# A four-layer graph network: the last layer's edges in tiles sorted by node, its keys and values projected in an earlier layer

## The chip, the cores and the metric

The kernel runs on one core of one Trainium2 chip. The metric is the device time of one execution in microseconds (us), median of three runs. A core has five engines that run their own instruction streams and meet at semaphores: PE (TensorE, matrix products), DVE (VectorE), ACT (ScalarE), POOL (GpSimd, which here only issues the indirect gathers) and SP (SyncE, which issues the plain transfers).

## What is computed

Four graph layers on 6,250 nodes of 128 features and 206,250 directed edges (self loops among them), each of the form x = x + layer(relu(layernorm(x))). Layer 0 is a graph attention in both directions (two passes over the edges), layer 1 a sum over neighbours, layer 2 a graph attention again. Layer 3 is an attention whose keys and values come from two arrays of edge features, one row of 128 per edge:

```python
def _L3_gnn_ref(q_nodes, k_edges, v_edges, edge_index, Wq, bq, Wk, bk, Wv, bv, Wo, bo):
    dst = edge_index[0]
    q = (q_nodes @ Wq.T + bq).reshape(n, HEADS, DH)          # 8 heads of 16
    k = (k_edges @ Wk.T + bk).reshape(e, HEADS, DH)
    v = (v_edges @ Wv.T + bv).reshape(e, HEADS, DH)
    score = jnp.einsum('ehd,ehd->eh', q[dst], k) * SCALE
    m = jax.ops.segment_max(score, dst, num_segments=n)
    ex = jnp.exp(score - m[dst])
    s = jax.ops.segment_sum(ex, dst, num_segments=n)
    w = ex / (s[dst] + 1e-16)
    aggr = jax.ops.segment_sum((v * w[..., None]).reshape(e, DIM), dst, num_segments=n)
    return aggr @ Wo.T + bo
```

The node by which layer 3 collects is `edge_index[0]`, the source; layers 1 and 2 and the first pass of layer 0 collect by the target, the second pass of layer 0 by the source.

## The kernel before

**Buckets.** Nodes lie in 49 blocks of 128. `bucket_edges` runs twice, with the target (names `t_`) and then with the source (`s_`) as key, each in 26 passes, and puts every edge into the bucket of its key's block, in units of four slots that POOL scatters to DRAM (`target_quads`, `source_quads`). A tile is 128 slots, a group G = 4 tiles (512 slots) of one block, and there are NG = 464 groups. `unpack` (`ut_`, `us_`) then turns the units into a table of slots in DRAM, four words for each: the node's place in its block as a number, the other node's row, and for the source order the edge's number (`by_target`, `by_source`). Each later pass over the edges loads that table first (`e_slot`), in pieces of 64 bytes.

**Passes over the edges.** One loop over the 464 groups each, unrolled by U = 4 (by 8 where a pass says so): `gat_edges` for `e0f_`, `e0b_` and layer 2, `sum_edges` for layer 1, `attention_edges` for layer 3. Names of the trace lose their digits, so that `e_...` stands for a buffer of layer 1, 2 or 3; line and time tell which. In `gat_edges`, POOL gathers rows of a node table (L635), ACT makes one-hot rows from distances (L655), DVE takes maxima (L754) and the logits `za`, `zb` (L780, L783). In `sum_edges`, POOL gathers the neighbours' rows, four indirect transfers a group into a ring of four (L1181); DVE makes a one-hot of the slots' places (L1216); PE multiplies it with the rows (L1206); and DVE adds the 128x128 sum to the block's accumulator (L1231), after it has loaded the block's number into a register. SP has nothing to do there after the table of slots.

**Layer 3.** `attention_edges` does for each group: POOL gathers four tiles of key features and four of value features (L1504). PE turns the tiles of both (L1578, L1593) and the one-hot (L1586), ACT copies them out of PSUM (L1527 to L1537), PE multiplies by the turned weights `att_wk` (L1600) and `att_wv` (L1608), and ACT copies keys and values (L1543, L1547). DVE copies the block's queries into `e_query` (L1689), PE spreads them on the slots (L1617), DVE multiplies with the keys (L1694) and sums over each head (L1698). For the maximum of every node and head, PE spreads the scores of one head at a time over 128x512 (L1628, four transposes with a broadcast operand for each of 8 heads), and DVE adds a matrix that is 0 on a slot's own node and very low elsewhere (`e_far`, L1533) and reduces it along the row (L1706, 8 a group). DVE then makes the new shift (L1717 to L1725), PE looks it up for the slots (L1636), DVE subtracts (L1731), ACT takes the exponential (L1557), DVE scales the values (L1736), PE adds up by node (L1642), and DVE rescales the accumulator and adds (L1743, L1746). The order on each engine is the one written in `group`: the spreads of the next group's heads alternate with the other steps of PE, and the maxima with those of DVE.

```python
                    between = {0: key_rows, 1: turn, 2: value_rows, 3: project_keys, 5: ask}
                    for h in range(H3):
                        if near:
                            spread(k + 1, r1, h)
                        if later and h in between:
                            between[h](k + 2, r2)
                        if h == 4:
                            add_up(k, r)
```

## Time and profile before

| | us |
|---|---|
| median of 3 runs | 20370.99 (20363.73 to 20375.41) |
| the profiled execution | 20359.46 |
| its span in the trace | 20357.4 |
| both bucket stages, with `unpack` | 0 to 2615 |
| layer 0, pass `e0f_` | 2829 to 5570 |
| layer 0, pass `e0b_` | 5762 to 8312 |
| layer 1, `sum_edges` | 8440 to 11030 |
| layer 2, pass | 11194 to 14017 |
| layer 3, `attention_edges` | 14232 to 20300 |

Between the passes lie short stages of node work (projections, layernorms) and, ahead of each pass, the load of its table of slots. Over the span PE is busy 65%, DVE 70%, ACT 34% and POOL 59% of the time; but these are means over stages that differ, so a stage is read by itself: which engine works most of it, at which granted clock, and how much of the DMA engines is used. The clock of a window is given as a share of 2.4 GHz, so that 0.50 is the lower of the two levels, 1.2 GHz. In a timeline the number in brackets is how long the engine had been idle, and what it waited for; a row marked x8 is eight instructions in a row (a product of 128x128 in f32 is two instructions on PE, a transpose one). "issue" is idle time for which the trace shows nothing that was waited for.

### The profile page before, as it was taken

How to read it: one execution, taken by the hardware profiler on the slowest of the kernel's cores; microseconds unless marked ns; L12 is line 12 of the kernel's file. 1: busy time of each engine (PE TensorE's matmuls, PEld its weight loads, DVE VectorE, ACT ScalarE, POOL GpSimd, SP SyncE). 2: the span in 40 equal slices, each digit the busy share in tenths (PEclk: the TensorE clock that was granted, in tenths of full speed). 3: DMA queues.
4: the chain of work that ended last, by engine and by line, in shares of the span. 5: the costliest groups of instructions: out<-in, count | busy, mean ns of one | idle time of the engine just before them, and what ended most of it. 6: DMA issues, size and time to landing. Idle time of an engine off the chain costs nothing. (4 is left out here: it accounts for less than half of the span.)

```text
span 20357.4 us, 371770 instructions
## 1 busy us (share of the span) xinstructions
PE 13251.8 (65%) x97628; PEld 12595.4 (62%) x97628; DVE 14339.8 (70%) x44653; ACT 6840.7 (34%) x18828; POOL 12042.8 (59%) x11989
## 2 busy tenths in 40 slices
PE   0202257777778888444444777775888888888887
PEld 0101147777667777433333777774888888888887
DVE  8979948888869999411112888885777777777775
ACT  0000125555546666100000555552333333333332
POOL 2625636666557777477771666663655565555553
PEclk8656668999879999655555898996888898898887
DMA  0000032212432222511114211114111111111114
GB/s 7 1 19 2 2 57 48 48 49 49 41 51 51 52 51 51 48 51 51 51 51 28 50 48 47 47 47 30 42 41 41 41 41 41 41 41 41 41 41 33
DMA packets 498339, 820.53 MB, mean 40 GB/s; under 512 B 281806, under 2 KB 316964, under 8 KB 497188
## 3 DMA queue, kind: packets, MB, share of 16 engines
q0 software_dynamic: 382976, 756.79, 18.1%
q1 hardware_dynamic: 114724, 58.22, 2.1%
q14 instruction: 604, 4.95, 0.1%
q8 instruction: 35, 0.57, 0.0%
HBM read 782.78 MB, written 31.46 MB: 40 GB/s over the span
## 5 line engine op out<-in xcount | busy, mean ns | idle before, releaser
L1706 DVE CUSTOM_DVE_ANT_0 e_junk<-e_spread_ps,e_far 128x512 bf16<-128x512 f32 x3712 | 2523.2, 690 | 1129.5 <-PE e_spread_ps L1628 991.8
L1504 POOL DMA_INDIRECT e_krow<-in_edge_attr,e_idx x1856 | 1803.3, 972 | 2072.4 <-PE e_row_ps L1593 1317.3
L635 POOL DMA_INDIRECT e_rows<-table,e_idx x1856 | 1842.4, 993 | 1300.0 <-issue 568.2
L1628 PE MATMUL e_spread_ps<-ident,e_score 128*128 128x128 f32 x14848 | 2498.1, 302 | 38.6 <-DVE e_gmax L1706 38.4
L635 POOL DMA_INDIRECT e0f_rows<-table,e0f_idx x1856 | 1823.9, 983 | 1140.4 <-issue 576.8
L635 POOL DMA_INDIRECT e0b_rows<-table,e0b_idx x1856 | 1849.1, 996 | 887.2 <-issue 546.2
L1181 POOL DMA_INDIRECT e_rows<-h_rows,e_idx x1856 | 1807.1, 974 | 759.8 <-issue 483.7
L1504 POOL DMA_INDIRECT e_vrow<-in_edge_attr_n,e_idx x1856 | 1752.4, 944 | 565.6 <-issue 497.0
L1628 PEld LDWEIGHTS e_spread_ps<-ident,e_score 128*128 128x128 f32 x14848 | 2012.2, 158 | 68.7 <-DVE e_gmax L1706 68.6
L1206 PE MATMUL e_sum_ps<-e_rows,e_hot 128*128 128x128 f32 x3712 | 958.0, 440 | 1507.2 <-DMA e_rows<-h_rows,e_idx 1492.3
L1206 PEld LDWEIGHTS e_sum_ps<-e_rows,e_hot 128*128 128x128 f32 x3712 | 826.3, 328 | 1638.8 <-issue 1518.7
L754 DVE CUSTOM_DVE_ANT_0 e0f_junk<-e0f_es_ps,e0f_far 128x512 bf16<-128x512 f32 x1856 | 1204.6, 686 | 134.7 <-ACT e0f_far L665 91.4
L1231 DVE TENSOR_TENSOR gat_acc<-gat_acc,e_sum_ps 128x128 f32 x464 | 133.5, 288 | 1652.6 <-PE e_sum_ps L1206 1652.6
L754 DVE CUSTOM_DVE_ANT_0 e_junk<-e_es_ps,e_far 128x512 bf16<-128x512 f32 x1856 | 1205.0, 686 | 115.9 <-ACT e_far L665 88.9
L754 DVE CUSTOM_DVE_ANT_0 e0b_junk<-e0b_es_ps,e0b_far 128x512 bf16<-128x512 f32 x1856 | 1204.9, 686 | 111.7 <-ACT e0b_far L665 73.8
L725 PE MATMUL e_sum_ps<-e_rows,e_hot 128*128 128x132 f32 x3712 | 603.4, 311 | 735.5 <-DVE e_rows L793 735.2
L1636 PE MATMUL e_misc_ps<-e_new,e_hot_t 128*128 128x8 f32 x3712 | 501.2, 261 | 892.0 <-DVE e_new L1722 892.0
L1636 PEld LDWEIGHTS e_misc_ps<-e_new,e_hot_t 128*128 128x128 f32 x3712 | 459.0, 194 | 980.4 <-DVE e_new L1722 980.4
L249 POOL DMA_INDIRECT source_quads<-s_send,s_to x416 | 606.1, 1457 | 693.9 <-ACT s_send L292 570.3
L725 PE MATMUL e0f_sum_ps<-e0f_rows,e0f_hot 128*128 128x132 f32 x3712 | 609.9, 313 | 618.3 <-DVE e0f_rows L793 617.8
L725 PEld LDWEIGHTS e_sum_ps<-e_rows,e_hot 128*128 128x128 f32 x3712 | 506.1, 209 | 771.7 <-DVE e_rows L793 771.4
L710 PE MATMUL e0f_es_ps<-ident,e0f_rows 128*128 128x128 f32 x7424 | 978.2, 290 | 0.3 <-DVE e0f_gmax L754 0.3
(488 smaller groups left out, 36313.2 us busy)
## 6 DMA issues: line engine op xcount, KB each, us to landing
e0f_rows<-table,e0f_idx POOLq DMA_INDIRECT x1856
e0b_rows<-table,e0b_idx POOLq DMA_INDIRECT x1856
e_rows<-h_rows,e_idx POOLq DMA_INDIRECT x1856
e_rows<-table,e_idx POOLq DMA_INDIRECT x1856
e_krow<-in_edge_attr,e_idx POOLq DMA_INDIRECT x1856
e_vrow<-in_edge_attr_n,e_idx POOLq DMA_INDIRECT x1856
target_quads<-t_send,t_to POOLq DMA_INDIRECT x416
source_quads<-s_send,s_to POOLq DMA_INDIRECT x416
```

The lines of the kernel that those rows point to most:

```text
L249: nc.gpsimd.indirect_dma_start(quads[:, :], bass.IndirectOffsetOnAxis(ap=to[:, h, t:t + 1], axis=0), send[:, h, t, :], None).then_inc(s_sc ...
L635: nc.gpsimd.indirect_dma_start(rows[:, r, j, :], None, table[:, :], bass.IndirectOffsetOnAxis(ap=idx[:, r, j:j + 1], axis=0)).then_inc(s_r ...
L710: mm = pe.transpose(es_ps[:, h, j * P:(j + 1) * P], rows[:, r, j, ROW + h:ROW + h + 1].to_broadcast([P, P]), const["ident"][:, :])
L725: mm = pe.matmul(sum_ps[:, :], hot[:, r % U, j, :], rows[:, r, j, 0:ROW], start=(j == 0), stop=(j == G - 1))
L754: nc.vector.tensor_tensor_reduce(junk[:, h, :], es_ps[:, h, :], far[:, r % U, :], 1.0, -2 * FAR, ALU.add, ALU.max, gmax[:, h:h + 1]).then_ ...
L1181: nc.gpsimd.indirect_dma_start(rows[:, r, j, :], None, table[:, :], bass.IndirectOffsetOnAxis(ap=idx[:, r, j:j + 1], axis=0)).then_inc(s_r ...
L1206: mm = pe.matmul(sum_ps[:, r, 0:D], hot[:, r, j, :], rows[:, r, j, :], start=(j == 0), stop=(j == G - 1))
L1231: nc.vector.tensor_tensor(acc_b, acc_b, sum_ps[:, r, 0:D], ALU.add).then_inc(s_add, 1)
L1504: nc.gpsimd.indirect_dma_start(ring[:, r % 2, j, :], None, t[:, :], bass.IndirectOffsetOnAxis(ap=idx[:, r, j:j + 1], axis=0)).then_inc(s[r ...
L1628: mm = pe.transpose(spread_ps[:, h % 2, j * P:(j + 1) * P], score[:, r % 2, j, h:h + 1].to_broadcast([P, P]), const["ident"][:, :])
L1636: mm = pe.matmul(new_ps[:, j, :], hot_t[:, r % 2, j * P:(j + 1) * P], new[:, r % 2, :], start=True, stop=True)
L1706: nc.vector.tensor_tensor_reduce(junk[:, h % 2, :], spread_ps[:, h % 2, :], far[:, r % 2, :], 1.0, -2 * FAR, ALU.add, ALU.max, gmax[:, h:h ...
```

## The change

**Slots become a plan.** The places of units are numbered by partition (partition times NGX plus group), with three more small DVE steps a pass, and the zeroing of the units in DRAM is issued behind the loads. `unpack` is left for the target order alone, and stores two planes of 128 x 1856 words (row and place). The passes load such planes, contiguous in each partition, in place of `e_slot`.

**The source order is sorted by node inside each tile.** The second `unpack` becomes `order_tiles`: a loop of 116 iterations with two halves of 8 tiles each. In a half PE turns the 8 tiles' keys (each spread over 128 columns), DVE for four tiles and ACT for the other four count how many keys are smaller, DVE makes a 128x1024 permutation (bf16) from the ranks, PE applies it with 8 small products, ACT copies the result. Two products with shifted identities then give every slot its neighbours' place, so that the first and the last slot of each run are marked. Five planes are stored.

**Keys and values are projected in layer 1's pass.** `sum_edges` also takes the edges in their own order, in 403 chunks of 512, one in each of the first 403 of the 464 groups. SP loads the two feature rows (2 x 256 KB, two chunks deep), PE turns them (8 transposes) and multiplies (4 products with `wk`, 4 with `wv`), ACT makes four copies of 128x512 a chunk, and SP stores 528 KB into a new table `kv_rows`: 264 words for an edge, keys and then values with a one behind each head.

**Layer 3.** `attention_edges` gathers one row of that table per slot (four indirect transfers a group, a ring of eight), and has no turning or projecting of edge features left. The one-hot moves from DVE to ACT (four `Abs` of 128x128 and one `Relu`), and it and its turned form lie in the buffer `h`. PE reads the block's number into a register and takes the queries from where they lie, without DVE's copy. The maxima are taken for a pair of groups at once: PE turns the 8 tiles' scores (with a column of ones, 72x128) and the marks of run starts, ACT copies, DVE runs one scan (72x128) that restarts at each run's start, PE turns it back, DVE keeps the last slot of each run (128x72), PE carries these to the nodes with 8 products of 9 columns, and DVE reduces them to each group's maximum in three small steps. Then follow two new shifts. All loops are unrolled by 8.

DVE's rows in layer 3 before, at the end of one group's maxima (`e_gmax`) and its new shift (`e_top`, `e_new`):

```order
L1706 ISA e_junk,e_gmax<-e_spread_ps,e_far 128x512
L1706 ISA e_gmax 128x1
L1694 TENSOR_TENSOR e_prod<-e_query_ps,e_key 128x512
L1717 ISA
L1717 TENSOR_TENSOR e_gmax<-e_gmax,att_queries 128x8
L1698 TENSOR_REDUCE e_score<-e_prod 128x32
L55 ISA
L1720 ISA
L1720 TENSOR_TENSOR e_top<-e_gmax,att_shift 128x8
```

DVE's rows in layer 3 after, at the head of the odd group of a pair (`e_node_ps` holds the carried maxima):

```order
L2043 TENSOR_TENSOR e_z<-e_score,e_new_ps 128x32
L2053 ISA
L2053 TENSOR_TENSOR att_acc<-att_acc,e_scale 128x136
L2056 REGISTER_ALU
L2057 TENSOR_TENSOR att_acc<-att_acc,e_sum_ps 128x136
L2074 REGISTER_ALU
L2016 TENSOR_SCALAR e_absent<-e_node_ps 128x8
L56 ISA
L2018 TENSOR_TENSOR e_top<-e_node_ps,e_absent 128x64
L56 REGISTER_ALU
L2021 TENSOR_REDUCE e_gmax<-e_top 128x16
L2048 TENSOR_TENSOR e_rows<-e_rows,e_w 128x4x136
```

Eight rows of 128x512 a group are gone; in their place stand small rows once in two groups, ahead of the messages (`e_rows`), which are now made in the gathered rows themselves.

PE's rows in layer 3 before, the last spreads and products of a group:

```order
L1626 REGISTER_ALU
L1628 MATMUL e_spread_ps<-ident,e_score 128x128 x4
L1604 REGISTER_ALU
L1608 MATMUL e_value_ps<-att_wv,e_vrow_t 128x128 x4
L1636 MATMUL e_misc_ps<-e_new,e_hot_t 128x8 x4
```

PE's rows in layer 3 after, the even group of a pair (`h` holds the one-hots, `e_best` the scan's result):

```order
L1901 MATMUL e_hot_ps<-ident,h 128x128 x4
L1917 ISA
L1918 REGISTER_ALU
L1919 MATMUL e_turn_ps<-ident,e_score 72x128
L1920 MATMUL e_turn_ps<-ident,e_ends 72x128
L1906 ISA
L1906 TENSOR_LOAD source_groups
L1906 ISA x2
L1911 ISA
L1911 MATMUL e_query_ps<-att_queries,h 128x128 x4
L1924 REGISTER_ALU
L1926 MATMUL e_back_ps<-ident,e_best 128x72
```

The spreads and the products with `att_wk` and `att_wv` are gone, the turned scores and the query's register load have come in, and behind the last row follow the sum by node and the 8 products that carry the maxima to the nodes.

PE's rows in layer 1 before, two groups:

```order
L1202 REGISTER_ALU
L1204 REGISTER_ALU
L1206 MATMUL e_sum_ps<-e_rows,e_hot 128x128 x4
L1202 REGISTER_ALU
L1204 REGISTER_ALU
L1206 MATMUL e_sum_ps<-e_rows,e_hot 128x128 x4
```

PE's rows in layer 1 after, one group:

```order
L1486 MATMUL e_turn_ps<-ident,e_raw 128x128 x8
L1500 REGISTER_ALU
L1501 REGISTER_ALU
L1503 REGISTER_ALU
L1505 MATMUL e_sum_ps<-e_rows,e_hot 128x128 x4
L1491 REGISTER_ALU
L1495 MATMUL e_proj_ps<-gat_wk,e_turned 128x128 x4
L1491 REGISTER_ALU
L1495 MATMUL e_proj_ps<-gat_wv,e_turned 128x128 x4
```

The sum over neighbours now stands between the turning of a chunk and its products.

The core of the diff:

```diff
@@ order_tiles (new, in place of the second unpack): one half of 8 tiles
+                    for t in range(T):
+                        mm = pe.transpose(key_ps[:, h, t // 4, (t % 4) * P:(t % 4 + 1) * P],
+                                          key_r[:, h, t:t + 1].to_broadcast([P, P]), const["ident"][:, :])
...
+                    for t in range(BYV):
+                        mm = nc.vector.tensor_scalar(junk_v[:, h, t, :], key_ps[:, h, t // 4, (t % 4) * P:(t % 4 + 1) * P],
+                                                     key_r[:, h, t:t + 1], 0.0, ALU.is_lt, ALU.add, accum_out=less[:, h, t:t + 1])
...
+                    for t in range(BYV, T):
+                        mm = nc.scalar.activation(junk_a[:, h, t, :], key_ps[:, h, t // 4, (t % 4) * P:(t % 4 + 1) * P], ACT.Sign,
+                                                  scale=-1.0, bias=key_r[:, h, t:t + 1], accum_out=less[:, h, t:t + 1])
...
+                    nc.vector.tensor_tensor(moves[:, h, :, :, :], lanes_2[:, :, :].unsqueeze(1).to_broadcast(wide),
+                                            rank[:, h, :].rearrange("p (c k) -> p c k", k=2).unsqueeze(2).to_broadcast(wide),
+                                            ALU.is_equal).then_inc(s_moves, 1)
...
@@ sum_edges: SP and ACT
+                def load(c, r, tail):
+                    if not (isinstance(c, int) and c < 2):
+                        sp.wait_ge(s_turn, c * 2 - 2)
+                    for t, a in ((0, keys), (1, values)):
+                        sp.dma_start(raw[:, r % 2, t, :, :], a[chunk_rows(c, tail), :].rearrange("(p j) d -> p j d", j=G)
+                                     ).then_inc(s_raw[r % 2], 16)
...
+                def store(c, r, tail):
+                    sp.wait_ge(s_taken, c * 2 + 2)
...
+                    sp.dma_start(kv[chunk_rows(c, tail), :].rearrange("(p j) d -> p j d", j=G), both[:, r % 2, :, :]
+                                 ).then_inc(s_both[r % 2], 16)
...
+                    if not (first and r == 0) and not (last and r + U - 1 >= U):
+                        act.wait_ge(s_rows[(r + U - 1) % U], (k - r) * (16 * G // U) + (16 * G if r else 0))
+                        index(k + (U - 1), (r + U - 1) % U)
+                    if chunk:
+                        turned_copy(chunk_of(k, r, last), r)
+                        take(chunk_of(k, r, last), r)
@@ attention_edges: DVE
-                    nc.vector.tensor_tensor_reduce(junk[:, h % 2, :], spread_ps[:, h % 2, :], far[:, r % 2, :], 1.0, -2 * FAR,
-                                                   ALU.add, ALU.max, gmax[:, h:h + 1]).then_inc(s_max, 1)
+                    nc.vector.tensor_tensor_scan(best[:, r // 2 % 2, :], turn_ps[:, P:2 * P], turned[:, r // 2 % 2, :],
+                                                 -2 * FAR, ALU.add, ALU.max).then_inc(s_best, 1)
...
@@ attention_edges: the order on PE
+                    if ahead:
+                        turn_hot(k + 4, (r + 4) % RU)
+                    if r % 2 == 0 and more:
+                        turn_scores(pair + 1, k + 2, (r + 2) % RU)
+                    if ahead:
+                        ask(k + 4, (r + 4) % RU)
+                    if r % 2 == 0 and more:
+                        turn_back(pair + 1, (r + 2) % RU)
+                    add_up(k, r)
+                    if r % 2 == 0 and more:
+                        to_nodes(pair + 1, k + 2, (r + 2) % RU)
+                    if r % 2 == 1 and more:
+                        for n in range(2):
+                            look_up(k + (1 + n), (r + 1 + n) % RU)
@@ attention_edges: the order on DVE
+                    logits(k, r)
+                    if not (first and r == 0):
+                        add(k - 1, (r - 1) % RU, blocks[r - 1] if r else block_of(k - 1))
+                    if r % 2 == 0 and more:
+                        running_maximum(pair + 1, (r + 2) % RU)
...
+                    if r % 2 == 1 and more:
+                        group_maximum(pair + 1, (r + 1) % RU)
+                    messages(k, r)
+                    if ahead:
+                        products(k + 4, (r + 4) % RU)
+                    if r % 2 == 0 and more:
+                        final_values(pair + 1, (r + 2) % RU)
...
```

On ACT a group of layer 3 now reads: the index, the copy of the turned one-hot of the group four ahead, in even groups the copy of the turned scores, the exponential, the one-hot of the group five ahead, and in odd groups the exponentials of the two shifts.

## Rows read from the trace of the kernel before

**Rows 1.** Busy time by stage: window, its length, then PE, PEld, DVE, ACT, POOL, granted clock, DMA share, GB/s.
```profile
2577.00:2615.00 38.00, 0.00 (x0) 0.00 (x0) 17.43 (x10) 0.00 (x0) 0.00 (x0) 0.50 0.40 163
2829.00:5570.00 2741.00, 2111.93 (x16704) 2073.11 (x16704) 2278.84 (x9279) 1570.39 (x4641) 1823.94 (x1856) 0.90 0.25 48
5762.00:8312.00 2550.00, 2054.69 (x16702) 2014.54 (x16703) 2280.27 (x9279) 1571.79 (x4632) 1849.06 (x1856) 0.94 0.27 51
8440.00:11030.00 2590.00, 1041.71 (x3964) 885.89 (x3964) 523.17 (x984) 104.20 (x487) 1807.06 (x1856) 0.50 0.22 47
11194.00:14017.00 2823.00, 2075.53 (x16704) 2036.96 (x16704) 2284.03 (x9280) 1571.51 (x4641) 1842.45 (x1856) 0.90 0.24 47
14232.00:20300.00 6068.00, 5087.54 (x39115) 4954.70 (x39116) 4386.03 (x13484) 1839.86 (x4190) 3555.70 (x3712) 0.89 0.17 40
```

**Rows 2.** Groups of instructions by line, the last layer's maxima and gathers.
```profile
L1706 DVE CUSTOM_DVE_ANT_0 e_junk<-e_spread_ps,e_far 128x512 bf16<-128x512 f32 x3712 | 2523.2, 690 | 1129.5 <-PE e_spread_ps L1628 991.8 <-DVE att_acc L1746 87.8 <-issue 38.2
L1504 POOL DMA_INDIRECT e_krow<-in_edge_attr,e_idx x1856 | 1803.3, 972 | 2072.4 <-PE e_row_ps L1593 1317.3 <-issue 502.6 <-ACT e_idx L1523 252.6
```

**Rows 3.** Timeline of the last layer's loop: start, length, engine, line, idle time before.
```profile
17011.12 0.69 DVE L1694 TENSOR_TENSOR e_prod<-e_query_ps,e_key 128x512 f32<-128x512 f32 x1
17011.84 0.69 DVE L1698 TENSOR_REDUCE e_score<-e_prod 128x32 f32<-128x512 f32 x1
17012.44 0.16 DVE L1720 TENSOR_TENSOR e_top<-e_gmax,att_shift 128x8 f32<-128x8 f32 x1
17012.86 1.06 PE L1636 MATMUL e_misc_ps<-e_new,e_hot_t 128*128 128x8 f32 x8 [1.83 <-DVE e_new L1722]
17014.24 0.23 ACT L1557 ACTIVATE e_w<-e_z 128x32 f32<-128x32 f32 x1 [1.01 <-DVE e_z L1731]
17015.11 0.60 PE L1586 MATMUL e_hot_ps<-ident,e_hot 128*128 128x128 f32 x4
17015.75 0.59 ACT L1531 COPY e_hot_t<-e_hot_ps 128x512 f32<-128x512 f32 x1 [0.29 <-PE e_hot_ps L1586]
17016.74 0.72 DVE L1736 TENSOR_TENSOR e_msg<-e_value,e_w 128x544 f32<-128x544 f32 x1
17018.69 1.09 PE L1642 MATMUL e_misc_ps<-e_msg,e_hot 128*128 128x136 f32 x8
17024.71 1.06 PE L1636 MATMUL e_misc_ps<-e_new,e_hot_t 128*128 128x8 f32 x8 [1.82 <-DVE e_new L1722]
```

**Rows 4.** Timeline of the neighbour sum of layer 1.
```profile
9703.82 0.69 DVE L1216 TENSOR_TENSOR e_hot<-lanes,e_slot 128x512 f32<-128x512 f32 x1 [0.57 <-issue]
9705.72 2.07 PE L1206 MATMUL e_sum_ps<-e_rows,e_hot 128*128 128x128 f32 x8 [2.98 <-DMA e_rows<-h_rows,e_idx]
```

**Rows 5.** Groups by line: the bucket stage's scan and one-hot, the two-way layer's distances.
```profile
L442 DVE TENSOR_TENSOR_SCAN s_state<-s_hot,s_delta 128x620 f32<-128x620 bf16 x130 | 177.1, 1429 | 0.9
L478 DVE TENSOR_TENSOR s_row_hot<-s_lanes,s_pq 128x2048 bf16<-128x2048 bf16 x104 | 116.7, 1184 | 0.0
L655 ACT ACTIVATE e0f_apart<-lanes,e0f_slot 128x128 f32<-128x128 f32 x1856 | 590.2, 389 | 0.2 <-issue 0.2
```

**Rows 6.** DMA issues: operand, queue, count, size of one issue, microseconds until it landed.
```profile
by_target<-ut_words SPq DMA_DIRECT2D x1, 3712.0 KB, 10.2
us_raw_i<-source_quads SPq DMA_DIRECT2D x1, 2320.0 KB, 8.7
e_slot<-by_target SPq DMA_DIRECT2D x2, 0.1 KB, 45.5
```

**Rows 7.** Waits of DVE in the first two-way pass: total, times, longest.
```profile
DVE e0f_za L780 <- issue: 176.9, 41, 13.4
```

**Rows 8.** The same for the second pass.
```profile
DVE e0b_za L780 <- issue: 9.9, 8, 1.2
```

**Rows 9.** The same for layer 2.
```profile
DVE e_za L780 <- issue: 251.2, 55, 14.4
DVE e_zb L783 <- issue: 79.8, 56, 5.5
```

More of the change, by code:

```diff
@@ L573, in groups_loop, with pairs_loop, gat_edges @@
         body(NG - unroll + r, r, False, True)
-def gat_edges(nc, const, tag, slots, group_block, table, ed, shift, acc):
+def pairs_loop(engine, body):
+    for r in range(RU):
+        body(r, r, r // 2, True, False)
+    with engine.Fori(1, NG // RU - 1) as i:
+        for r in range(RU):
+            body(i * RU + r, r, i * (RU // 2) + r // 2, False, False)
+    for r in range(RU):
+        body(NG - RU + r, r, (NG - RU) // 2 + r // 2, False, True)
+def gat_edges(nc, const, tag, order, group_block, table, ed, shift, acc):
     AHEAD = 3
@@ L1661, in _, with group @@
[L1661 to L1668 removed]
+                def group(k, r, pair, first, last):
+                    ahead, more = not (last and r + 4 >= RU), not (last and r + 2 >= RU)
+                    if ahead:
[10 more added lines that the diff above has]
+                    if r % 2 == 1 and more:
+                        for n in range(2):
+                            look_up(k + (1 + n), (r + 1 + n) % RU)
@@ new lines, in group @@
+                    if r % 2 == 0 and more:
+                        final_values(pair + 1, (r + 2) % RU)
+                    if r % 2 == 1 and more:
+                        for n in range(2):
+                            blocks[r + 1 + n] = block_of(k + (1 + n))
+                            new_shift(k + (1 + n), (r + 1 + n) % RU, blocks[r + 1 + n], pair + 1)
+                    if ahead:
+                        scores(k + 4, (r + 4) % RU)
+                for r in range(4):
+                    products(r, r)
+                    scores(r, r)
```

828 lines of the change are left out of this document (522 added, 306 removed).

## The prediction, made before the changed kernel was run

> **What bounds the kernel now.** I read the busy times by stage first [rows 1], because the whole-span shares mix stages that have different limits. The six rows show three kinds of stage. The three two-way passes of layers 0 and 2 run 2741, 2550 and 2823 us with DVE about 2280 us busy and the clock near full. Layer 1 runs 2590 us with PE only 1042 us busy and the granted clock at 0.50, the lower level; POOL, 1807 us, is the busiest, and the DMA engines are used by 0.22. Layer 3 takes 6068 us, 30% of the span, with PE 5088 us and DVE 4386 us busy, shares of 0.84 and 0.72, at a clock of 0.89. The groups by line say what fills it: the maxima (L1706), 3712 x 0.690 = 2523 us of DVE, which wait 992 us more for the spreads of PE [rows 2]. In the timeline one group is the distance between two look-ups, 17012.86 to 17024.71, or 11.85 us at full clock [rows 3]; the mean is 6068/464 = 13.08, a tenth more.
>
> **Layer 3.** The change takes from each group 8 spreads and maxima, the turning of 8 feature tiles and 8 projections, and half of POOL's gathers. What is left must be walked as a chain, since the order on PE, ACT and DVE is fixed and the steps hand over to each other twice per group. Prices are those of the same shapes [rows 3].
> Even group: PE turns the one-hot 0.60, ACT copies it 0.59, ACT copies the turned scores (72x128; estimate 0.25, just above the 0.23 of the small exponential), DVE scans 128 columns (0.38; by the 620-column scan of 1.43 us it would be 0.30 [rows 5]), DVE scales the messages 0.72, multiplies the products 0.69, keeps the run ends 0.19, PE carries the maxima to the nodes with 8 products, twice the eight rows of a look-up, 2.12. With 0.35 of handovers that is 5.9 us.
> Odd group: turn 0.60, copy 0.59, queries 1.06 (four products, eight rows), products 0.69, first new shift 0.55 until it can be looked up (three steps of 0.16 and a wait) and 0.45 for its rest, the block's register 0.57 (the idle time that such a load shows ahead of L1216 [rows 4]), second shift 0.55, its look-up 1.06, handovers 0.35: 6.5 us.
> The sum by node (1.09) runs on PE while DVE is at the products and the shifts. ACT's new one-hot is 4 x 0.32 + 0.60 = 1.9 us a group (1570 us of ACT busy in 464 groups that hold the same distances [rows 1, 5] leave no more than that for it) and stands behind the exponential, off the chain. So a pair takes 12.4 us, and with 6% for clock and jitter (before: 10%, but with PE fuller) 13.1, or 6.55 a group: 464 x 6.55 = 3040 us, rounded up to **3050, -3018**. From below POOL bounds it: 4 gathers of 0.97 and 0.27 of issue [rows 2] are 4.97 a group or 2300 us; 5.3 a group, 2460 us, if the chain overlaps better than I walked it. From above: at half clock PE's steps of the chain (0.60 + 2.12 + 0.60 + 1.06 + 1.06 = 5.4 a pair) count twice, 17.8 a pair or 9.45 a group with the same jitter, 4385 us.
>
> **Layer 1.** A group lasts 5.58 us now, and POOL needs 4.97 of it; PE waits 2.98 us ahead of its sum for the gathered rows [rows 4]. Into this gap come 8 transposes (1.2 at full clock, 2.1 at half) and 8 products (2.1 and 4.1) beside the sum (1.06 and 2.07): 4.4 us at full, 8.3 at half clock. The other bound is the load chain. With two buffers SP loads chunk c+2 only behind the store of chunk c, which waits for ACT's copies; so two chunks pass in one landing plus turn 1.2, copy 0.6, sum 1.1, product 1.1, copy 0.6 and handovers, about 5.1 us. The landing is 512 KB beside a store of 528 KB and the gathers: at the 2320 KB in 8.7 us of a plain load [rows 6] 2 us alone, some 5 to 7 us shared. That is 5.1 to 6.1 us a chunk. I take 6.0 in the 403 groups with a chunk and 5.58 in the other 61, at a clock like that of the two-way passes, since PE would then be about as busy as it is there (0.77) [rows 1]: 2418 + 340 = 2758, **+170**. Bounds: -100 (POOL's 4.97 everywhere would be -280, but the gathers now share the queues) and +1095 (8.3). What hides the rest of it is PE's wait for the gathers; if the gathers come later because of the bulk transfers, that cover is late as well.
>
> **Sorting the tiles.** Nothing like `order_tiles` runs before; its parts have near rows. A half of 8 tiles costs DVE four counts of 128x128 with their accumulators (about 0.28 each, from the 0.69 of 128x512 and the 0.08 of its reading), two small steps and half of a 128x2048 one-hot, 0.59 [rows 5]: 2.0 us. ACT has four of 0.32 and two copies: 1.7. PE has eight transposes, 1.2 at full and 2.1 at half clock, and eight small products, some 0.9. Two halves are in flight, but the steps of a half follow one another (turn, count, rank, permutation, move, copy). I take PE as the limit and at the clock of layer 1, 0.50 [rows 1], 2.95 a half: 116 x 5.9 = 684 us, plus 45 for load, neighbours and store, minus the 38 of the old `unpack` [rows 1]: **+690**. Bounds: DVE alone, 116 x 4 = 464, +470; everything serial, 6.8 a half, +1585.
>
> **Small terms.** The table of slots took 45.5 us ahead of each pass, in 64-byte pieces [rows 6]. A plan of 1.9 MB in long pieces should take 7 us and layer 3's four planes of 3.7 MB some 11, by 2320 KB in 8.7 and 3712 KB in 10.2 [rows 6]: 5 x 45.5 - 4 x 7.3 - 11.5, **-187**. Three small DVE steps of about 0.16 in 26 passes of two buckets are **+25**; the zeroing behind the loads is cost at nothing, because POOL's first scatter comes hundreds of microseconds later; if that is not so it costs tens. The target's `unpack` has half the words, **-9**. Turning `wk` and `wv` earlier is the same work in another place.
> The two-way passes keep their body: 0. Yet the same body takes 2741, 2550 and 2823 us [rows 1], and DVE's unexplained "issue" waits at `za` and `zb` are 177, 10 and 331 us [rows 7, 8, 9], tens of waits of about 5 us, so some 58 a pass, one for each loop turn of eight groups. Whatever makes them can move with the code around it: between -464 (all like the second) and +355 (all like the third).
> The Trainium skill, page *Runtime: NRT & Kernel Launch*, section Instruction fetch mechanics, says that most engines hold two blocks of 256 instructions, fetched in sequence, and that a taken branch to a block outside of them stalls until it is fetched. By that rule the position of the loop decides: counted from the built programs, DVE's loop body spans three blocks in the first pass and in layer 2 now and two in the second pass; after the change three in both passes of layer 0 and two in layer 2. The rows agree as far as they go, with stalls in just the two passes; what it gives is the first rival.
>
> **Sum.** 20357.4 - 3018 + 170 + 690 - 187 + 25 - 9 = 18028 of span. The profiled execution is 20359.46, 2.1 over its span, and the median 11.5 above that: **18,045**, said as 18,050. Differences under 0.2% are about what a measurement of this kernel can't tell from none.
>
> **The rivals.**
> *The two-way passes trade places.* If the waits hang on where the loop lies in DVE's stream, the second pass becomes like the first (+191) and layer 2 like the second (-273): net -80, 17,970. For it: the waits come about once per loop turn, in loops that are alike. Against: nothing else shows what they are. The sum is still near.
> *PE stays at half clock in layer 1.* For it: the pass runs wholly at 0.50 now, with PE in pieces of 2 us and gaps of 3 [rows 1, 4], and gaps remain. Then 8.3 us in 403 groups, +925 on the forecast: 18,970. Against it: the two-way passes have gaps too and are at 0.90 and 0.94.
> *The same in layer 3*, where PE falls from 84% to about 75%: 9.45 a group, 4385 us, so +1335: 19,385.
> *Better overlap.* Layer 3 at 5.3 a group, -590: 17,460; the sort at its low end would add -220.
> *Slower than before.* The bulk transfers of layer 1 run beside the gathers' small pieces no faster than the table of slots did, whose 237,568 slots of 16 bytes took 45.5 us [rows 6], 83 GB/s. At that rate the 1.06 MB of a chunk take 12.8 us: 403 x 6.8 = +2740, 20,790. The break-even is at 11.8 us a chunk, since 2321 us are to be lost over 403 chunks. Against it: the pieces are 2 to 4 KB. The Trainium skill, page *DMA: Bandwidth & Descriptors*, section Queues, rings and completion order, says that an engine takes turns between its queues by whole packets; by that a gather waits behind bulk packets, which speaks for this rival. No run here shows it.
>
> **How the numbers follow.** Forecast 0.56, trade of places 0.14, layer 1 at half clock 0.12, better overlap 0.09, layer 3 at half clock 0.06, slower 0.03. The range runs from 17,400, just under better overlap, to 18,950, where the layer 1 rival begins; what lies outside is about 0.2. All cases but the last are faster by far more than 0.2%; same 0.01 for mixtures near the break-even.
>
> **What would show it.** Layer 3's window near 3050 us, with the scan, the run ends and the 8 products in a chain and POOL no longer waiting long; layer 1's near 2760 with a clock well above 0.50; a new stage of about 730 us in place of the 38 us one; loads of the plan at 7 to 12 us; and the two-way passes within 20 us of 2741, 2550 and 2823. It would be wrong above all if PE's clock in layer 1 stays at 0.50, if the chain of layer 3 has a step that I walked as parallel, or if the sort is serial.

## The result, and the profile after

The changed kernel takes 18673.29 us, median of 4 runs (18629.78 to 18700.74), against 20367.76 us before (20363.73 to 20375.41): a ratio of 0.9166, 95% interval 0.9148 to 0.9184. The forecast was 18,050 with a range of 17,400 to 18,950. The sign and the range hold; the point is 623 us too low.

The profiled execution has a span of 18676.9 us, 1680.5 less than before. To compare the passes fairly, the next two tables run from the first to the last sum that DVE adds in each pass. Of the kernel before (first and second pass of layer 0, layer 1, layer 2, layer 3; columns as in [rows 1]):

```profile
2855.80:5570.20 2714.40, 2095.98 (x16609) 2059.16 (x16607) 2266.75 (x9231) 1555.83 (x4598) 1804.34 (x1836) 0.91 0.25 48
5787.50:8312.80 2525.30, 2039.49 (x16599) 2001.06 (x16598) 2268.28 (x9231) 1559.32 (x4598) 1829.77 (x1836) 0.94 0.27 51
8450.20:10859.00 2408.80, 955.95 (x3704) 824.52 (x3704) 453.69 (x924) 90.31 (x459) 1800.30 (x1850) 0.50 0.24 50
11221.20:14016.00 2794.80, 2059.02 (x16598) 2022.43 (x16597) 2271.48 (x9232) 1556.82 (x4598) 1822.62 (x1835) 0.90 0.24 47
14276.90:20216.80 5939.90, 5011.23 (x38771) 4894.06 (x38769) 4337.30 (x13393) 1818.66 (x4148) 3522.38 (x3677) 0.90 0.18 41
```

Of the kernel after, with the sort of the tiles ahead of them (its first row, from its first load to the next stage's):

```profile
2592.80:3323.90 731.10, 577.91 (x3720) 489.38 (x3720) 517.72 (x2572) 421.76 (x2320) 0.13 (x1) 0.61 0.02 10
3527.00:6301.50 2774.50, 2109.27 (x16609) 2072.75 (x16607) 2269.77 (x9231) 1542.97 (x4598) 1802.48 (x1836) 0.89 0.24 47
6481.70:9248.70 2767.00, 2170.06 (x16599) 2135.11 (x16598) 2273.17 (x9230) 1534.82 (x4598) 1807.62 (x1835) 0.88 0.25 47
9350.00:11937.60 2587.60, 1762.88 (x13368) 1686.78 (x13366) 453.06 (x924) 952.38 (x2070) 1799.99 (x1849) 0.87 0.71 212
12258.10:14999.90 2741.80, 2149.31 (x16598) 2114.78 (x16598) 2270.84 (x9230) 1536.47 (x4598) 1783.45 (x1836) 0.89 0.25 48
15220.10:18535.50 3315.40, 2727.92 (x17523) 2482.95 (x17523) 1839.19 (x6232) 1376.81 (x4587) 1803.57 (x1825) 0.81 0.30 75
```

The third and the fifth row of before show a slip in the prediction: its windows [rows 1] ran on into the node work behind the passes. Layer 1's pass is 2409 us, not 2590, and layer 3's 5940, not 6068 (from their first gather to their last sum, 2418 and 5984).

| term | predicted, us | measured, us |
|---|---|---|
| layer 3 (first gather to last sum 5984 before, 3355 after) | -3018 | -2629 |
| layer 1 | +170 | +179 |
| sort of the tiles (731 for 34) | +690 | +697 |
| loads of the plan (five, 45.5 each before) | -187 | -187 |
| buckets and the target's `unpack` | +16 | +13 |
| first pass of layer 0 | 0 | +60 |
| second pass of layer 0 | 0 | +242 |
| layer 2 | 0 | -53 |

So two things are to be explained: 389 us in layer 3, and a net 249 us in three passes whose code the change hardly touches. The loads are as cheap as the plain load suggested [rows 6]; operand, queue, count, size and time to landing of layers 1 and 2, and of layer 3:

```profile
e_plan<-by_target SPq DMA_DIRECT2D x2, 1856.0 KB, 7.4
e_plan<-by_source SPq DMA_DIRECT2D x1, 3712.0 KB, 11.3
```

In the sort, PE has the lower clock for most of the time (0.61 in the mean) and is busy 578 of 731 us. Its loop runs from 2602 to 3287, 685 us, for 684 predicted. The timeline of one half shows the two PE steps at the half clock's prices, 1.94 and 1.08 us, as assumed. It is not so in every half: at 2904.29 PE waits 0.41 us for DVE's counts, and at 2906.02 the products take 0.57 us. So the sum comes out with some steps faster than assumed and with waits that it did not have:

```profile
2900.12 0.35 DVE L683 TENSOR_SCALAR_CACHE_REDUCE os_junk_v<-os_key_ps,os_key_r 128x128 bf16<-128x128 f32 x1 [0.66 <-PE os_key_ps L599]
2900.83 1.94 PE L599 MATMUL os_key_ps<-ident,os_key_r 128*128 128x128 f32 x8
2901.95 0.69 DVE L697 TENSOR_TENSOR os_moves<-os_lanes,os_rank 128x1024 bf16<-128x1024 bf16 x1
2902.80 1.08 PE L607 MATMUL os_tidy_ps<-os_raw_i,os_moves 128*128 x8
```

In layer 3, the timeline of one pair of groups (start, length, engine, line; idle time before and its end in brackets) shows the walked chain step by step:

```profile
17000.62 2.07 PE L1911 MATMUL e_query_ps<-att_queries,h 128*128 x8 [0.77 <-ACT h L1847]
17002.73 0.69 DVE L1993 TENSOR_TENSOR e_prod<-e_query_ps,e_rows 128x512 f32<-128x512 f32 x1 [1.37 <-PE e_query_ps L1911]
17004.41 1.06 PE L1940 MATMUL e_new_ps<-e_new,h 128*128 128x8 f32 x8
17005.52 0.17 DVE L2030 TENSOR_TENSOR e_lim<-e_gmax,att_queries 128x8 f32<-128x8 f32 x1 [0.88 <-DVE att_shift L2037]
17006.26 1.06 PE L1940 MATMUL e_new_ps<-e_new,h 128*128 128x8 f32 x8 [0.79 <-DVE e_new L2034]
17008.12 0.59 ACT L1847 COPY h<-e_hot_ps 128x512 f32<-128x512 f32 x1 [1.49 <-PE e_hot_ps L1901]
17008.85 2.07 PE L1911 MATMUL e_query_ps<-att_queries,h 128*128 x8 [0.34 <-ACT h L1847]
17008.90 0.42 DVE L2004 TENSOR_TENSOR_SCAN e_best<-e_turn_ps,e_turned 72x128 f32<-72x128 f32 x1 [1.05 <-ACT e_turned L1856]
17009.24 0.69 DVE L2048 TENSOR_TENSOR e_rows<-e_rows,e_w 128x544 f32<-128x544 f32 x1
17010.96 0.69 DVE L1993 TENSOR_TENSOR e_prod<-e_query_ps,e_rows 128x512 f32<-128x512 f32 x1 [1.03 <-PE e_query_ps L1911]
17011.57 0.22 DVE L2009 TENSOR_TENSOR e_final<-e_back_ps,e_ends 128x72 f32<-128x72 f32 x1
17011.92 1.88 PE L1933 MATMUL e_node_ps<-e_final,h 128*128 128x9 f32 x16
```

The order is as predicted, queries, products, two shifts with their look-ups, turn, copy, scan, messages, run ends, the eight carrying products. The sizes differ most in two places. The queries take 2.07 us here, priced 1.06: PE has the lower clock there, while the look-ups at 17004.41 and 17006.26 and the carrying at 17011.92 run at the full one. And the second shift starts after 0.88 us of idle time, where 0.57 was priced. One step is on the path that was walked in the odd group alone: in the even group too DVE waits for the queries (1.03 us, at 17010.96). At the price of 1.06 they would have ended at 17009.91, with the messages (17009.93), so this wait as well is the lower clock's.

For the passes, the answer is in a row that the prediction had not read: the DMA queue by which instructions are loaded. Packets, megabytes and share of time in the first pass, the second pass and layer 2 of the kernel before:

```profile
q14 instruction: 285, 2.33, 0.3%
q14 instruction: 9, 0.07, 0.0%
q14 instruction: 282, 2.31, 0.3%
```

And after:

```profile
q14 instruction: 283, 2.32, 0.3%
q14 instruction: 285, 2.33, 0.2%
q14 instruction: 284, 2.33, 0.3%
```

In the second pass before there were 9 packets; now there are 285 as in the others. With about 57 loop turns that is five packets of 8 KB each turn. DVE's waits at `za`, ten us in all before [rows 8], show it (total, times, longest; second pass after):

```profile
DVE e0b_za L968 <- issue: 195.2, 46, 4.6
```

The first pass and layer 2 fetched as much before as after, and still moved by +60 and -53 us; the number of packets does not explain these two.

### The profile page after: what moved, and what is told of

Its sections match the earlier page's. It is cut to its first block and busy times, and to the rows that moved or that the text cites. A ratio compares the mean times of both kernels' runs of the same rounds, so it can differ in the third digit from the quotient of the medians.

```text
span 18676.9 us, 357130 instructions
## 1 busy us (share of the span) xinstructions
PE 12586.5 (67%) x89676; PEld 11774.4 (63%) x89677; DVE 12350.6 (66%) x40180; ACT 7630.6 (41%) x23224; POOL 10240.5 (55%) x10138
## 5 line engine op out<-in xcount | busy, mean ns | idle before, releaser
L1821 POOL DMA_INDIRECT e_rows<-kv_rows,e_idx x1856 | 1833.8, 988 | 1689.1 <-PE e_sum_ps L1947 880.0
L913 PE MATMUL e0b_sum_ps<-e0b_rows,e0b_hot 128*128 128x132 f32 x3712 | 634.7, 322 | 597.0 <-DVE e0b_rows L981 596.5
L898 PE MATMUL e0b_es_ps<-ident,e0b_rows 128*128 128x128 f32 x7424 | 1016.3, 297 | 0.3 <-DVE e0b_gmax L942 0.3
L898 PE MATMUL e_es_ps<-ident,e_rows 128*128 128x128 f32 x7424 | 1006.2, 295 | 0.3 <-DVE e_gmax L942 0.3
L1911 PE MATMUL e_query_ps<-att_queries,h 128*128 x3712 | 779.4, 376 | 280.2 <-ACT h L1847 274.6
L898 PEld LDWEIGHTS e0b_es_ps<-ident,e0b_rows 128*128 128x128 f32 x7424 | 967.5, 154 | 1.0 <-issue 0.4
L898 PEld LDWEIGHTS e_es_ps<-ident,e_rows 128*128 128x128 f32 x7424 | 954.8, 153 | 1.0 <-issue 0.4
L913 PEld LDWEIGHTS e0f_sum_ps<-e0f_rows,e0f_hot 128*128 128x128 f32 x3712 | 513.3, 211 | 701.1 <-DVE e0f_rows L981 700.0
L1911 PEld LDWEIGHTS e_query_ps<-att_queries,h 128*128 128x128 f32 x3712 | 675.0, 273 | 439.4 <-issue 439.4
L898 PEld LDWEIGHTS e0f_es_ps<-ident,e0f_rows 128*128 128x128 f32 x7424 | 933.0, 150 | 1.0 <-issue 0.4
```

The lines of the kernel that those rows point to most:

```text
L898: mm = pe.transpose(es_ps[:, h, j * P:(j + 1) * P], rows[:, r, j, ROW + h:ROW + h + 1].to_broadcast([P, P]), const["ident"][:, :])
L913: mm = pe.matmul(sum_ps[:, :], hot[:, r % U, j, :], rows[:, r, j, 0:ROW], start=(j == 0), stop=(j == G - 1))
L1821: nc.gpsimd.indirect_dma_start(rows[:, r, j, :], None, kv[:, :], bass.IndirectOffsetOnAxis(ap=idx[:, r, j:j + 1], axis=0)).then_inc(s_rows ...
L1911: mm = pe.matmul(query_ps[:, j * D:(j + 1) * D], hot_t[:, r % U, j * P:(j + 1) * P], queries[:, bass.ds(b, 1), 0:D].rearrange("p b q -> p ...
```

## The experiments

All runs are of the changed kernel with one edit, or of the edits together. Layer 3 is compared by its window from first to last sum, 3315 us at a clock of 0.81 in the changed kernel.

**Idle work for PE in layer 3 (fill).**

```diff
+                def fill(n):
+                    for t in range(n):
+                        pe.transpose(back_ps[:, 256:384], const["ident"][:, :], const["ident"][:, :])
...
+                    if r % 2 == 1:
+                        fill(4)
                     if ahead:
                         ask(k + 4, (r + 4) % RU)
...
                         for n in range(2):
+                            fill(4)
                             look_up(k + (1 + n), (r + 1 + n) % RU)
```

> The changed kernel with idle work for PE in layer 3: in each odd group 12 transposes of a constant into an unused part of a PSUM bank, 4 ahead of the query products and 4 ahead of each look-up, places where PE was idle 0.8 us. Nothing reads them. Theory A, the granted clock: layer 3 took 3355 us, 14.46 a pair, because PE got 0.80 of its clock (half the steps of the chain at 1.2 GHz) after the quiet odd half. Then the clock rises to 0.93 or more, a pair falls to about 12.9 and the time by about 350 us, to 18,320. Theory B, the chain's waits and handovers: the clock is no matter, the idle work lengthens the path where the wait was shorter than the work: +100 to +400 us, 18,800 to 19,100.

Measured: 18555.86 us, ratio to before 0.9103 (0.9088 to 0.9118). Layer 3 in run fill:

```profile
15235.50:18437.70 3202.20, 2890.75 (x20294) 2672.36 (x20293) 1840.79 (x6233) 1376.58 (x4587) 1825.36 (x1825) 0.86 0.32 77
```

The clock rose to 0.86 (theory A: 0.93 or more) and the pass fell by 113 us although PE had 12 more transposes a pair. So the clock matters, by about a third of what theory A gave; theory B's loss did not come.

**Block registers loaded earlier (blocks).**

```diff
+                    if r % 2 == 1 and more:
+                        for n in range(2):
+                            blocks[r + 1 + n] = block_of(k + (1 + n))
                     if ahead:
                         products(k + 4, (r + 4) % RU)
...
                         for n in range(2):
-                            blocks[r + 1 + n] = block_of(k + (1 + n))
                             new_shift(k + (1 + n), (r + 1 + n) % RU, blocks[r + 1 + n], pair + 1)
```

> The changed kernel with the two block registers of the next pair loaded by DVE ahead of the products, where DVE waits 1.4 us for the queries, in place of between the shifts. Theory B (the walked chain, in which the load of 0.57 to 0.88 us stands between the two shifts): 0.6 to 0.9 us a pair less, -140 to -200 us. Theory A (PE's clock and busy time set the pair): under -60 us, as PE only waits elsewhere.

Measured: 18530.93 us, 0.9095 (0.9079 to 0.9110). Layer 3 in run blocks:

```profile
15233.10:18394.00 3160.90, 2838.48 (x17524) 2721.75 (x17523) 1822.25 (x6233) 1376.73 (x4587) 1825.91 (x1825) 0.75 0.32 78
```

The pass is 154 us shorter, 0.67 us a pair, inside theory B's range: the load was on the chain. It came although the clock fell to 0.75. Single microseconds of this run show when it falls (PE's busy time is the first number behind the length, the clock the third from the end):

```profile
17009.00:17010.00 1.00, 0.81 (x7) 0.54 (x7) 0.37 (x2) 0.32 (x1) 0.80 (x1) 1.00 0.32 72
17010.00:17011.00 1.00, 0.59 (x5) 0.60 (x6) 0.54 (x2) 1.00 (x5) 0.69 (x2) 1.00 0.41 110
17011.00:17012.00 1.00, 1.00 (x8) 1.00 (x7) 0.49 (x1) 0.97 (x4) 0.70 (x2) 0.50 0.29 89
17012.00:17013.00 1.00, 1.00 (x6) 1.00 (x6) 0.82 (x3) 0.46 (x2) 0.65 (x1) 0.50 0.51 135
17013.00:17014.00 1.00, 1.00 (x6) 1.00 (x5) 0.91 (x4) 0.00 (x0) 0.00 (x0) 0.50 0.47 135
17014.00:17015.00 1.00, 1.00 (x9) 1.00 (x9) 0.30 (x1) 0.00 (x0) 0.00 (x0) 0.79 0.00 0
```

PE waits for ACT's copy of the turned one-hot in 17009 and 17010, and from 17011 the clock is at its lower level, 1.2 GHz, for three microseconds in which PE is busy throughout. The other half of the pair does the same.

**Idle work just ahead of the queries (gap).** On top of blocks:

```diff
+                    fill(5 if r % 2 else 4)
                     if ahead:
                         ask(k + 4, (r + 4) % RU)
```

> The kernel with the early block loads (run blocks), and with idle transposes of PE just ahead of the query products, 5 in odd and 4 in even groups, where PE waits 0.82 and 0.60 us for ACT's copy of the turned one-hot; in run blocks the granted clock goes to 0.50 for some 3 us right behind each of these two waits. Theory A (the quiet stretch costs the clock): the clock of layer 3 rises from 0.75 to 0.95 or more and a pair falls from 13.6 to about 12 us: layer 3 from 3161 to about 2800, -360 us against run blocks, near 18,170. Theory B (the clock doesn't hang on this stretch): the clock stays near 0.75 and the 9 transposes cost up to 1.4 us a pair, +0 to +320 us.

Measured: 18388.60 us, 0.9026 (0.9012 to 0.9040). Layer 3 in run gap:

```profile
15236.00:18242.00 3006.00, 2711.32 (x19602) 2546.73 (x19601) 1816.63 (x6233) 1376.34 (x4587) 1859.59 (x1825) 0.88 0.34 82
```

155 us less than blocks at a clock of 0.88, 12.98 us a pair, with nine more transposes a pair. Theory A holds in kind, at less than half of its 360 us; the unchanged clock and the loss of theory B did not come. The clock did not reach the 0.95 of theory A. One gap is left, ahead of the look-ups; run full below fills it.

Not every quiet stretch is followed by the lower clock. In run best2 below PE waits 0.89 us ahead of the look-ups at 16007.90, and the clock stays at 1.00 for the next 13 us.

**The index copies of layer 1 on DVE (index).** ACT's copies and the wait ahead of them are taken out; DVE makes them ahead of its add:

```diff
...
                     dve.wait_ge(s_sum, k + 1)
+                    if not last:
+                        index(k + U, r)
                     nc.vector.tensor_tensor(acc_b, acc_b, sum_ps[:, r, 0:D], ALU.add).then_inc(s_add, 1)
```

> The changed kernel with the gathers' index copies of layer 1 on DVE, ahead of its add, in place of on ACT behind the copies of keys and values. If layer 1 (2596 us) is bound by POOL, whose gathers wait 176 us for ACT's index: 2450 us, so about -140. If it is bound by the landing of the edge features, for which PE waits 563 us: no change within 30 us.

Measured: 18926.16 us, 0.9286 (0.9270 to 0.9301), 253 us worse than the changed kernel, 229 of them in layer 1's pass (2817 us); both expectations missed. In the changed kernel two waits of layer 1 are these (total, times, longest):

```profile
PE e_turn_ps L1486 <- DMA e_raw<-in_edge_attr_n: 563.4, 289, 5.2
POOL e_rows L1436 <- ACT e_idx L1463: 176.3, 117, 6.2
```

And in run index:

```profile
POOL e_rows L1436 <- DVE e_idx L1513: 467.7, 233, 6.7
```

On ACT the index is made once the rows of the group four before have landed. On DVE it was made behind the wait for PE's sum, and in PE's order that sum stands behind the turning of a chunk: POOL, which must not wait in this pass, now waited 468 us for its index. That the copy is small says nothing about when it comes.

**The place of the loops in DVE's code (pad64, pad128, align, align2).** Semaphore increments that nobody waits for stand once ahead of a loop of DVE and move all its later code. In pad64 and pad128 they stand ahead of the first two-way pass alone; in align and align2 ahead of each of the three, in the numbers of `PADS`:

```diff
+                for _ in range(PADS[tag]):
+                    dve.sem_inc(s_pad, 1)
```

> The changed kernel with 64 semaphore increments that nobody waits for, put once ahead of DVE's loop in the first two-way pass; they move DVE's later code by 63 instructions and cost some 4 us themselves. Loop starts modulo 256 go from 188, 146 and 23 (first pass, second pass, layer 2) to 251, 209 and 86. Theory C, the position of the code sets the stall of 4 us at each loop turn: some pass changes by 100 us or more; with the value 94 that had no stall before, layer 2 at 86 should lose its stall and take about 2560 us, the others stay near 2800. Theory D, the stall comes from something else than the position: all three stay within 30 us of 2800, 2794 and 2768.

> The changed kernel with 128 increments ahead of the first two-way pass only: starts at 59, 17 and 150 modulo 256. Theory C with a narrow set of good positions near 94 modulo 128: all three passes keep 280 to 285 packets and 2700 to 2840 us. If the set is a wide one, at least one pass drops to about 10 packets and 2530 us. Theory D: times as in the changed kernel, 2774, 2767 and 2742 from first to last sum.

> The changed kernel with 163, 171 and 248 semaphore increments that nobody waits for, each put once ahead of DVE's loop of a two-way pass (some 35 us in all), so that the loops start at 94, 222 and 90 modulo 256, which is 94, 94 and 90 modulo 128. The second pass before the change started at 94 and fetched 9 packets of instructions; every other start so far (136, 224, 188, 146, 23, 251, 209, 86) went with 282 to 285 packets in its pass, five a loop turn. Theory C (position decides, with a period of 128, and few positions are good): all three passes fetch about 10 packets and take 2530 to 2570 us, so -650 to -700 us with the cost of the increments, near 18,000. With a period of 256 the second pass keeps its stalls: near 18,220. Theory D (not the position): 285 packets each as in the changed kernel, and the time goes up by the 35 us.

Run pad64 took 18766.31 us and pad128 18688.58 (one execution each): from first to last sum the passes were 2734, 2838 and 2808 us in the first, 2774, 2758 and 2716 in the second, with 283 to 285 packets in every pass. In fill, blocks and gap, which leave these passes where they are, each stays within 10 us of the changed kernel, so the -40, +71 and +66 us of pad64 come with the place. But they are less than theory C's 100 and more than theory D's 30, and layer 2 kept its stall, against the forecast. Run pad128, at most 26 us from the changed kernel, decides nothing: both theories allowed it. Run align took 19190.83 us, 0.9418 (0.9403 to 0.9432). Its passes and layer 3:

```profile
3531.00:6340.10 2809.10, 2100.21 (x16612) 2065.40 (x16610) 2272.36 (x9231) 1542.17 (x4601) 1790.20 (x1834) 0.89 0.26 46
6522.00:9071.00 2549.00, 2074.01 (x16598) 2036.16 (x16597) 2267.83 (x9231) 1551.46 (x4598) 1826.40 (x1833) 0.92 0.30 50
12119.10:14927.40 2808.30, 2067.91 (x16603) 2031.45 (x16601) 2267.85 (x9230) 1550.38 (x4598) 1813.99 (x1827) 0.89 0.26 46
15147.80:19111.70 3963.90, 3298.11 (x17523) 3019.31 (x17523) 1834.10 (x6232) 1385.48 (x4587) 1778.66 (x1825) 0.66 0.26 63
```

Only the second pass lost its packets (9) and fell to 2549. And layer 3, whose loop the increments also moved, began to fetch: 282 packets in its window where it had 6, its clock at 0.66, 649 us longer. The forecast places were wrong: the second pass, put at 222, ran without fetching, and the first, put at 94, did not. They had been counted in the built program, which differs by some instructions a stage from what runs, so I counted again in the trace's own records.

Run best had the places of align together with the early block loads and the idle transposes of gap. It was expected at 17,490 us, or at 17,850 or 18,170 if only one of the two helped. It took 18696.94, 0.9178 (0.9165 to 0.9190), 308 us more than gap alone. The passes took 2810, 2546 and 2807 us, and layer 3 took 3466 at a clock of 0.78, with 282 packets in its window: it fetched as in align, and the filled gaps do not make up for that.

> The changed kernel with 26, 48 and 7 semaphore increments that nobody waits for, each put once ahead of DVE's loop of a two-way pass. The places are now read from the trace: in straight code the instruction queue starts a packet of 8 KB at every 128th instruction of DVE (in the first pass' head at 835, 966, 1094, 1223), so that a page begins some way ahead of 66 to 71 modulo 128, counted in the trace's instructions. A body of 368 then lies in three pages only if it begins within 17 instructions behind a page's start, and in four otherwise. The second pass with 9 packets began at 74 in this count (run align), at 61, 125 and 126 it fetched; this run puts the three loops at 71, 70 and 67 and leaves layer 3's loop of 268, which fits three pages from 117 of 128 places, at 65. Theory C in this form: 10 packets in each of the three passes, each 2530 to 2560 us from first to last sum (2774, 2767, 2742 in the changed kernel), layer 3 as it was: -620 to -680 us, near 18,020. Theory D: no change.

Measured: 18152.43 us, 0.8915 (0.8901 to 0.8928), 521 us less than the changed kernel for 81 idle instructions. The instruction queue in the three passes of run align2:

```profile
q14 instruction: 8, 0.07, 0.0%
q14 instruction: 9, 0.07, 0.0%
q14 instruction: 8, 0.07, 0.0%
```

Layer 2 and layer 3 of run align2:

```profile
11724.70:14255.20 2530.50, 2062.71 (x16598) 2025.30 (x16597) 2268.94 (x9231) 1551.63 (x4598) 1833.20 (x1836) 0.93 0.28 51
14475.40:18012.10 3536.70, 3014.16 (x17523) 2770.31 (x17523) 1850.86 (x6233) 1376.76 (x4587) 1791.80 (x1825) 0.72 0.28 70
```

The other two passes took 2525.2 and 2524.5, and layer 2 2530.5: all as the second pass before. Theory C holds in its last form, and it holds for all three loops at once. Layer 3 did not stay as it was, and so the total missed its -620: with 7 packets in its window, where there had been 6, it took 3537 us at a clock of 0.72, where 3315 had been at 0.81. What lowered the clock is open. The place by itself need not: in pad64 and pad128, which move that loop too, layer 3 took 3319 and 3322 us.

**Together (best2), then four buffers (ring), then the last gap (full).**

> Run gap (early block loads, idle transposes ahead of the query products) with the increments of run align2. Layer 3's loop of 271 begins at 69 modulo 128. If theory C holds in this form the gains add: 18,389 - 650 = about 17,740. If only one or two loops lost their stalls: 17,950 to 18,200.

Measured: 17616.40 us, 0.8650 (0.8638 to 0.8662); the passes took 2524, 2524 and 2527, and layer 3 3004 at a clock of 0.88. The gains add, and 251 us more: with the filled gaps layer 3 keeps its clock, which run align2 lost.

Layer 1's loop is unrolled by U = 4, and not by 8 as the other passes, so that `raw` gets four buffers:

```diff
-        raw = sb("raw", [P, 2, 2, G, D])
+        raw = sb("raw", [P, U, 2, G, D])
...
-                        load(i * U + r + 1, (r + 1) % U, False)
+                        load(i * U + r + 3, (r + 3) % U, False)
```

> Run best2 with four buffers in place of two for the edge features of layer 1, so that SP loads three chunks ahead and no longer waits for the store before. If the landing of the features sets layer 1 (PE waited 563 us for it), the pass falls from 2571 us to about 2450, where POOL's gathers bound it, and the time to about 17,500. If POOL's gathers and the shared DMA engines set it, the pass stays within 40 us.

Measured: 17496.40 us, 0.8588 (0.8575 to 0.8601). Layer 1 in run ring:

```profile
8856.40:11256.50 2400.10, 1718.46 (x13368) 1628.08 (x13366) 453.37 (x925) 914.83 (x2068) 1791.15 (x1849) 0.89 0.77 228
```

2400 us, 171 less than in best2: the time of the pass before the change, which projected nothing. The landing of the features behind SP's wait for the store was the whole price of layer 1's term, within some 10 us. At a DMA share of 0.77 the bulk transfers add nothing to the pass that shows.

> Run ring with 5 more idle transposes of PE a pair, ahead of the first look-up, where PE still waits 0.9 us and the granted clock falls in most pairs. Theory A: the clock of layer 3 rises from 0.88 to 0.96 or more and the pass falls from 3003 to about 2870 us, so -130 against run ring. Theory B: no gain, or up to +160 us from the work itself.

Measured: 17471.69 us, 0.8575 (0.8563 to 0.8586), within the spread of ring. Layer 3 in run full:

```profile
14339.30:17308.30 2969.00, 2796.08 (x20757) 2620.36 (x20757) 1815.79 (x6232) 1377.14 (x4587) 1861.90 (x1825) 0.90 0.34 83
```

The pass is 37 us shorter than in ring (3006), the clock 0.90 rather than the 0.96 of theory A, whose -130 us did not come. What is left of the clock's loss is open. This is the fastest version, 6.4% under the changed kernel.

## Why the prediction was right where it was, and where it failed

- **What bounds the kernel.** Right for layer 3 and for layer 1's gathers. But the windows were read off carelessly: counted from first gather to last sum, they held 84 us of other work in layer 3 and 172 in layer 1. In layer 3 this overstated what could be saved by 84 of the 389 us that are missing.
- **Layer 3, the chain.** Right in its order and in most sizes: 12.4 us a pair at full clock; run gap, without one register load, took 12.98 at 0.88. The failed step is the term "with 6% for clock and jitter". The granted clock was 0.81, about the share of time at 1.2 GHz being 0.38; 0.38 of the 5.4 us of PE steps on the chain is 2.1, so 14.5 a pair by an estimate from these numbers, and 14.3 were measured. The same working comes near for gap (13.1 for 12.98, less the load of 0.57) and align2 (15.4 for 15.3), but gives 14.5 for run blocks, which took 13.65, so it is a rough one. The walked chain itself had PE idle ahead of the queries and of the look-ups (0.77 and 0.79 us in the timeline above), and I did not ask what that does to the clock. The second, smaller miss is the register load between the shifts, 0.88 for 0.57, and the walk left out the queries of the even group, for which DVE waited 1.03 us. The rival "half clock in layer 3" was the right mechanism at a part of its price. That the lower clock costs this time is shown by fill and gap, where idle work raised it and the pass got shorter; which quiet stretches lower it is not.
- **Layer 1.** +170 for +179, but with luck, by two errors that cancel: the pass was 5.2 us a group and not 5.58, and a chunk's group took 5.65 and not 6.0. The clock did rise, to 0.87, about as forecast, and the rivals of half clock and of slow bulk transfers fell. That the load chain with two buffers is the binding one was argued, and run ring shows it. The rival of slow transfers leaned on the Trainium skill, page *DMA: Bandwidth & Descriptors*, section Queues, rings and completion order, by which a DMA engine takes turns between its queues by whole packets. No cost of it shows in the length of the pass: in run ring it takes 2400 us beside the bulk transfers, and 2409 before, without them.
- **The sort.** Right in size, +690 for +697, with PE at the lower clock taken as the limit. PE was busy for 578 of the 731 us at a mean clock of 0.61, so the size holds with other parts than those of the sum; no run tried what the limit is.
- **Small terms.** Right within 10 us. In the last sum 18028 + 2.1 + 11.5 is 18,042 and not 18,045, which changes nothing.
- **The two-way passes at nothing.** Failed: +249 us. The forecast weighed the position of the loops, and made a rival of it with -80. Its half on the second pass came (+242 for +191), its half on layer 2 did not (-53 for -273), and the first pass lost 60. That the stalls are the fetching of the loop's own code is shown by the packets and by align2; what was wrong was the measure, and with it the places. The Trainium skill, page *Runtime: NRT & Kernel Launch*, section Instruction fetch mechanics, gives two blocks of 256 instructions as what an engine holds. Here the packets of the queue are 8 KB and start some 128 of DVE's instructions apart in straight code (at 835, 966, 1094 and 1223 ahead of the first pass). Three loops of 368 ran without fetching with their beginnings at 71, 70 and 67 modulo 128, where by that spacing they span three packets, and fetched five a turn where they span four. On the size the measurement decides. The same section says that a taken branch out of what is held stalls. The runs agree: a pass that fetches took 189 to 313 us more than one that does not, 3.3 to 5.5 us a turn of 57. Why the stall differs from place to place, with the same number of packets, is open, and with it the 60 us of the first pass and the 53 of layer 2.

## What to carry to other kernels

Before a stage that a change "does not touch" is put at nothing, read the row of the instruction queue for that stage: here a loop that fetched its own code each turn took 7 to 12% longer than the same loop without, instructions added ahead of it on its engine could move it from the one to the other, and a few idle instructions in the right place were the cure. On a chain with PE in it, price PE's steps at the clock that the gaps will leave, not at the clock of the fuller loop before; two waits of under a microsecond a pair, filled with idle transposes, were worth 155 us. And where a buffer's refill waits for the store of the last result, try more buffers before giving the stage a price.

## What the runs showed of the hardware that was not expected

- A loop of 368 instructions on DVE ran at 2525 us a pass where it needed no fetch and at 2714 to 2838 where each turn fetched five packets of 8 KB. Layer 3's loop of 268 took 3964 us with 282 packets in its window (run align) and 3315 with 6.
- A quiet stretch of under a microsecond of PE was followed by some three microseconds at 1.2 GHz, while PE was busy throughout (run blocks, 17011 to 17013), but not every such stretch was (run best2, 16007). With the same code for layer 3, the clock of its pass was 0.81 in the changed kernel and 0.72 in run align2; the cause is open.
- Layer 1 moved 228 GB/s at a DMA share of 0.77, more than four times what it moved before (50), and the pass with its gathers got no longer by it (2400 us for 2409).
